# Two attention heads in the row halves of TensorE, banks in rings of three, the causal mask added in the row maximum, loops unrolled

## What was changed

The two heads of a pair are staged in rows 0 to 47 and 64 to 111 of one tile, so that a matmul reads 48 (M) or 50 (E) rows of one half, and consecutive matmuls use different halves. One copy of k serves M and E; v is read in place, with no staged copy. Both M and E have three banks, used in a ring that runs on over all units. TensorE issues two E, two M, and then V. The order of the maxima in a unit is by query tile first, where it was by head first. In the causal cores the mask product is gone: VectorE adds a mask while it takes the maximum, in one instruction. The maxima go out by four small DMAs a unit, where there were two. The loops over the sequences are unrolled on all engines, and GpSimd's small addition ahead of each triangle is gone. The diff, cut:

```diff
-def load_group(eng, b, g, qk_scr, v_pad, staging, staged):
-
-    q_st, kM_st, kE_st, v_st = staging
-    tokens, heads = bass.ts(b, SEQ), slice(GROUP * g, GROUP * (g + 1))
-    q_rows, k_rows = (scr.rearrange("j (d h) t -> (j d) h t", h=HEADS)[:, heads, tokens] for scr in qk_scr)
-    eng.dma_start(q_st[g][0:TERM_ROWS, :, :], q_rows).then_inc(staged[g], 16)
-    eng.dma_start(kM_st[g][0:TERM_ROWS, :, :], k_rows).then_inc(staged[g], 16)
-    eng.dma_start(kE_st[g][0:TERM_ROWS, :, :], k_rows).then_inc(staged[g], 16)
-    eng.dma_start(v_st[g][:, :, :, :], v_pad[:, bass.ts(b, TPS), heads, :]).then_inc(staged[g], 16)
-
-
-def attention8_prep(env, st, cfg, qk_scr, v_pad, staging, staged, part, sent, consts):
+def load_group(eng, b, g, qk_scr, staging, staged):
+
+    q_st, k_st = staging
+    tokens = slice(b * SEQ, (b + 1) * SEQ)
+    q_rows, k_rows = (scr.rearrange("j (d h) t -> (j d) h t", h=HEADS) for scr in qk_scr)
+    for r in range(2):
+        heads, rows = slice(GROUP * g + 2 * r, GROUP * g + 2 * r + 2), slice(HALF_ROWS * r, HALF_ROWS * r + TERM_ROWS)
+        eng.dma_start(q_st[g][rows, :, :], q_rows[:, heads, tokens]).then_inc(staged[g], 16)
+        eng.dma_start(k_st[g][rows, :, :], k_rows[:, heads, tokens]).then_inc(staged[g], 16)
...
+            if mask is not None:
+                nc.vector.memset(mask[:, 0:SEQ - P], 0.0)
+                nc.vector.tensor_copy(mask[:, SEQ - P:SEQ], w["mask"][:, :])
...
-    q_st = [st.sb(f"q_st{s}", [P, GROUP, SEQ], BF16) for s in range(SLOTS)]
-    kM_st = [st.sb(f"kM_st{s}", [P, GROUP, SEQ], BF16) for s in range(SLOTS)]
-    kE_st = [st.sb(f"kE_st{s}", [P, GROUP, SEQ], BF16) for s in range(SLOTS)]
-    v_st = [st.sb(f"v_st{s}", [P, TPS, GROUP, 32]) for s in range(SLOTS)]
-    zeroed = st.sem("zeroed")
+    q_st, k_st = ([st.sb(f"{n}{s}", [P, 2, SEQ], BF16) for s in range(SLOTS)] for n in ("q_st", "k_st"))
     with nc.Block() as block:
         @block.vector
         def _(dve):
-            for tile in (*kE_st, *kM_st[:2]):
-                last = nc.vector.memset(tile[:, :, :].rearrange("p h t -> p (h t)").bitcast(F32), 0.0)
-            last.then_inc(zeroed, 1)
-            dve.wait_ge(zeroed, 1)
-            for tile in kE_st:
-                nc.vector.memset(tile[MAX_ROW:MAX_ROW + M_PARTS, :, :], -1.0)
-
-        @block.gpsimd
-        def _(pool):
-            for tile in (*q_st, *kM_st[2:]):
-                nc.gpsimd.memset(tile[:, :, :].rearrange("p h t -> p (h t)").bitcast(F32), 0.0)
-    return q_st, kM_st, kE_st, v_st
-
-
-def attention8_core(env, st, cfg, qk_scr, v_pad, o_raw, staging, staged, sent, consts):
+            for tile in k_st:
+                for r in range(2):
+                    nc.vector.memset(tile[HALF_ROWS * r + 32:HALF_ROWS * (r + 1), :, :], -1.0)
...
-    E_BANKS, M_BANKS = (4, 2) if causal else (2, 4)
-    FIRST_BANKS = 4
-    T_STEP = 3
-    e_bank, m_bank, o_bank, t_bank = env.bank[0:E_BANKS], env.bank[E_BANKS:E_BANKS + M_BANKS], env.bank[6], env.bank[7]
+    UNITS = BATCH * GROUPS
+    RING = 3
+    e_bank, m_bank, o_bank, t_bank = env.bank[0:3], env.bank[3:6], env.bank[6], env.bank[7]
...
+    def half(r):
+        return slice(HALF_ROWS * r, HALF_ROWS * r + TERM_ROWS)
+
+    def with_max(r):
+        return slice(HALF_ROWS * r, HALF_ROWS * r + TERM_ROWS + M_PARTS)
+
+    def m_step(s):
+        qt, j, r = s // GROUP, s % GROUP // 2, s % 2
+        return qt, j, r, 2 * TPS * r + TPS * j + qt
+
+    def e_step(s):
+        kt, j, r = s // GROUP, s % GROUP // 2, s % 2
+        return kt, j, r, 2 * r + j
+
+    def pe_m(pe, i, s):
+        (qt, j, r, _), g, n = m_step(s), i % GROUPS, STEPS * i + s
         if s == 0:
-            pe.wait_ge(staged[g], 64 * (b + 1))
-
-        if not first:
-            pe.wait_ge(max_done, (GROUPS * b + g) * STEPS + s + 1 - M_BANKS + MAX0)
-        elif STEPS * g + s >= FIRST_BANKS:
-            pe.wait_ge(max_done, g * STEPS + s + 1 - FIRST_BANKS + MAX0)
-        out = first_bank(g, s) if first else m_bank[s % M_BANKS]
-        mm = nc.tensor.matmul(out[:, 0:keys_to(qt)], q_st[g][:, h, qt * P:(qt + 1) * P], kM_st[g][:, h, 0:keys_to(qt)],
-                              start=True, stop=not causal)
-        if causal:
-            mm = nc.tensor.matmul(out[:, qt * P:(qt + 1) * P], identb[:, :], mask[:, :], start=False, stop=True)
-        mm.then_inc(m_ready, 1)
-
-    def pe_t(pe, b, g, first=False):
-        i = GROUPS * b + g
-        pe.wait_ge(max_done, MAX0 + STEPS * i + STEPS)
-        if not first:
+            pe.wait_ge(staged[g], 64 * (i // GROUPS + 1))
+        if n >= RING:
+            pe.wait_ge(max_done, n + 1 - RING)
+        nc.tensor.matmul(m_bank[n % RING][:, 0:keys_to(qt)], q_st[g][half(r), j, qt * P:(qt + 1) * P], k_st[g][half(r), j, 0:keys_to(qt)],
...
+                         start=True, stop=True).then_inc(m_ready, 1)
...
+    def pe_e(pe, i, s):
+        (kt, j, r, _), g, n = e_step(s), i % GROUPS, STEPS * i + s
         if s == 0:
-            pe.wait_ge(m_rows[g], 16 * M_PARTS * (b + 1))
-        pe.wait_ge(exp_done, (GROUPS * b + g) * STEPS + s + 1 - E_BANKS + EXP0)
-        nc.tensor.matmul(e_bank[s % E_BANKS][:, q_from(kt):SEQ], kE_st[g][:, h, kt * P:(kt + 1) * P],
-                         q_st[g][:, h, q_from(kt):SEQ], start=True, stop=True).then_inc(e_ready, 1)
-
-    def pe_v(pe, b, g, kt):
-        i = GROUPS * b + g
+            pe.wait_ge(m_rows[g], 32 * M_PARTS * (i // GROUPS + 1))
+        if n >= RING:
+            pe.wait_ge(exp_done, n + 1 - RING)
+        nc.tensor.matmul(e_bank[n % RING][:, q_from(kt):SEQ], k_st[g][with_max(r), j, kt * P:(kt + 1) * P],
+                         q_st[g][with_max(r), j, q_from(kt):SEQ], start=True, stop=True).then_inc(e_ready, 1)
...
+    def pe_unit(pe, i):
+        for s in range(0, STEPS, 2):
+            for k in range(2):
+                pe_e(pe, i, s + k)
+            if i + 2 < UNITS:
+                for k in range(2):
+                    pe_m(pe, i + 2, s + k)
+            if s == 0 and i + 1 < UNITS:
+                pe_t(pe, i + 1)
+            if s == GROUP - 2 and i:
+                pe_v(pe, i - 1, TPS - 1)
+            if s % GROUP == GROUP - 2 and s >= GROUP:
+                pe_v(pe, i, s // GROUP - 1)
...
+    def dve_max(dve, i, s):
+        (qt, j, r, col), n = m_step(s), STEPS * i + s
+        dve.wait_ge(m_ready, n + 1)
+        src, out = m_bank[n % RING][:, 0:keys_to(qt)], rowmax[i % 2][:, col:col + 1]
+        if causal:
+            nc.vector.tensor_tensor_reduce(out=src, in0=src, in1=mask[:, SEQ - keys_to(qt):SEQ], scale=1.0,
+                                           scalar=-3.0e38, op0=ALU.add, op1=ALU.max, accum_out=out).then_inc(max_done, 1)
+        else:
+            nc.vector.tensor_reduce(out, src, AX.X, ALU.max).then_inc(max_done, 1)
...
+    def dve_unit(dve, i):
         for s in range(STEPS):
-            if with_m:
-                dve_max(dve, *ahead(b, g, 2), s)
-            if s == T_STEP and with_t:
-                dve_split(dve, *ahead(b, g, 1))
-
-    def act_keep(act, b, g):
-        i = GROUPS * b + g
-        act.wait_ge(pv_done, PV0 + TPS * (i + 1))
-        nc.scalar.copy(o_raw[:, g, bass.ts(b, SEQ)], o_bank[:, :]).then_inc(o_kept, 1)
-
-    def act_group(act, b, g):
-        i = GROUPS * b + g
+            if i + 2 < UNITS:
+                dve_max(dve, i + 2, s)
+            if s == 2 and i + 1 < UNITS:
+                dve_split(dve, i + 1)
...
+    def act_unit(act, i):
         for s in range(STEPS):
-            kt, h = divmod(s, GROUP)
-            if h == 0:
-                act.wait_ge(pv_done, TPS * i + kt + 1 - TPS + PV0)
-            act.wait_ge(e_ready, STEPS * i + s + 1)
-            nc.scalar.activation(probs[:, kt, h, q_from(kt):SEQ], e_bank[s % E_BANKS][:, q_from(kt):SEQ], ACT.Exp,
+            (kt, _, _, h), n = e_step(s), STEPS * i + s
+            if s % GROUP == 0 and i:
+                act.wait_ge(pv_done, TPS * (i - 1) + kt + 1)
+            act.wait_ge(e_ready, n + 1)
+            nc.scalar.activation(probs[:, kt, h, q_from(kt):SEQ], e_bank[n % RING][:, q_from(kt):SEQ], ACT.Exp,
                                  scale=scale).then_inc(exp_done, 1)
-            if s == GROUP + 1 and g:
-                act_keep(act, b, g - 1)
-        if g == GROUPS - 1:
-            act_keep(act, b, g)
-
-    def pool_group(pool, b, g):
-
-        i = GROUPS * b + g
+            if s == GROUP + 1 and i:
+                act_keep(act, i - 1)
...
-            nc.gpsimd.tensor_tensor(tock[:, kt:kt + 1], tick[:, :], tick[:, :], ALU.add)
...
+                row = q_st[g][HALF_ROWS * r + MAX_ROW + j:HALF_ROWS * r + MAX_ROW + j + 1, :, :].rearrange("p h (t q) -> p (h t) q", q=P)
+                sp.dma_start(row, m_part[i % 2][2 * TPS * r:2 * TPS * (r + 1), j, :]).then_inc(m_rows[g], 16)
...
-            with pe.Fori(0, LAST) as b:
-                for g in range(GROUPS):
-                    pe_group(pe, b, g)
-            for g in range(GROUPS):
```

(168 more changed lines are left out.)

33 lines of the change are left out of this document (4 added, 29 removed).

## The computation

```python
logits = jnp.einsum('bhqd,bhkd->bhqk', q, k) * scale           # d = 8
logits = logits + (1.0 - mask)[None, None, :, :] * big_neg     # l1a, l2a only: causal
attn = jax.nn.softmax(logits, axis=-1)
out = jnp.einsum('bhqk,bhkd->bhqd', attn, v)
```

## Where the time went without the edit

| what | value |
|---|---|
| median of 3 runs (lowest, highest) | 2485.5 us (2482.68, 2486.5) |
| the profiled execution's own time, and its span | 2485.18 us, 2482.9 us |
| busy over the span: PE, DVE, ACT, POOL | 1950.1, 1794.4, 1009.8, 882.1 us |
| core l1a: first and last exponential start | 807.2, 960.9 us |
| core l1f: first and last exponential start | 1122.6, 1320.6 us |
| core l2a: first and last exponential start | 1562.9, 1716.4 us |
| l1a, mean of a maximum of 128, 256, 384, 512 columns | 285, 419, 556, 683 ns |
| l1a, mean of an exponential of 128, 256, 384, 512 columns | 277, 385, 516, 602 ns |
| l1a, M matmul of 512 columns, mask matmul, means | 402, 226 ns |
| granted PE clock, 807 to 867 us and 1122 to 1222 us | 0.97, 0.98 |
| setting the staging buffers, DVE memsets | 738.7 to 753.7 us |

### Profiler output for the unedited kernel

The page is one execution under the profiler, slowest core; times in us unless marked ns, Lnnn a source line. Parts: engine busy times, 40 slices in busy tenths (PEclk is TensorE's granted clock), DMA queues, the critical chain, the costliest instruction groups (busy, mean ns, idle before and its releaser), DMA issues. The chain is left out here.

```text
span 2482.9 us, 31666 instructions
## 1 busy us (share of the span) xinstructions
PE 1950.1 (79%) x8554; PEld 960.9 (39%) x8554; DVE 1794.4 (72%) x3275; ACT 1009.8 (41%) x1957; POOL 882.1 (36%) x835
## 2 busy tenths in 40 slices
PE   4988988898464996759996884896865888848997
PEld 2433433343252443522223432342641233236775
DVE  4788888886555773278873485784266999969998
ACT  1333433343232663016772101564035666524553
POOL 3566766665111231120000013232001666633443
PEclk8999999999586997579998897998586898858998
DMA  2000000000006450153330006452002000020000
GB/s 84 3 5 5 5 2 5 5 5 1 26 1 159 73 94 13 53 151 62 62 49 10 0 1 167 75 88 33 4 16 51 1 0 0 0 86 1 0 0 18
DMA packets 108078, 87.77 MB, mean 35 GB/s; under 512 B 21446, under 2 KB 102508, under 8 KB 107340
## 3 DMA queue, kind: packets, MB, share of 16 engines
q1 hardware_dynamic: 107404, 86.41, 15.9%
q10 hardware_dynamic: 576, 0.20, 0.0%
HBM read 47.32 MB, written 19.92 MB: 27 GB/s over the span
## 5 line engine op out<-in xcount | busy, mean ns | idle before, releaser
L503 PE MATMUL bank<-stg_kM_st,stg_q_st 128*128 128x512 bf16 (+3 forms) x768 | 255.9, 343 | 67.2 <-PEq L265 55.2
L2182 ACT ACTIVATE l0a_core_probs<-bank 128x512 f32<-128x512 f32 x256 | 152.1, 598 | 324.6 <-PE bank L2095 318.8
L521 PE MATMUL bank<-stg_q_st,stg_kE_st 128*128 128x512 bf16 (+3 forms) x768 | 243.9, 334 | 18.8 <-ACT l1f_core_probs L584 4.9
L1497 POOL TENSOR_TENSOR l3scan_hc<-l3scan_state,l3scan_c_sb 128x512 f32<-128x512 f32 x128 | 162.1, 1269 | 82.1 <-DVE l3scan_state L1479 72.8
L555 DVE TENSOR_REDUCE l1f_core_rowmax<-bank 128x1 f32<-128x512 f32 x256 | 158.7, 680 | 35.8 <-PE bank L503 35.3
L2022 DVE TENSOR_REDUCE l0a_core_rowmax<-bank 128x1 f32<-128x512 f32 x256 | 168.9, 665 | 18.6 <-PE bank L2002 17.1
L1437 PE MATMUL bank<-l3scan_hc,ident 128*128 128x512 f32 x256 | 153.0, 689 | 30.1 <-DVE l3m_zs L1489 21.0
L584 ACT ACTIVATE l1f_core_probs<-bank 128x512 f32<-128x512 f32 x256 | 139.2, 598 | 80.0 <-PE bank L521 80.0
L2212 POOL TENSOR_TENSOR l0a_core_total<-l0a_core_total,l0a_core_probs 128x1024 f32<-128x1024 f32 x64 | 155.0, 2422 | 8.6 <-ACT l0a_core_probs L2182 1.6
L2002 PE MATMUL bank<-l0a_core_k_hi,l0a_core_q_split 128*128 128x512 f32 x256 | 149.8, 594 | 8.2 <-DVE l0a_core_rowmax L2022 5.1
L1479 DVE TENSOR_TENSOR_SCAN l3scan_state<-l3scan_decay,bank 128x512 f32<-128x512 f32 x128 | 153.9, 1208 | 1.5 <-ACT l3scan_decay L1459 1.5
(11 more groups left out here) (509 smaller groups left out, 4538.5 us busy)
## 6 DMA issues: line engine op xcount, KB each, us to landing
l3g_w<-in_l3f_w SPq DMA_DIRECT2D x18, 256.0 KB, 5.6
stg_v_st<-l1a_v_v_pad SPq DMA_DIRECT2D x16, 256.0 KB, 5.1
stg_v_st<-l1f_v_v_pad SPq DMA_DIRECT2D x16, 256.0 KB, 5.0
stg_v_st<-l2a_v_v_pad SPq DMA_DIRECT2D x16, 256.0 KB, 4.9
stg_q_st<-l1a_q_scr SPq DMA_DIRECT2D x16, 192.0 KB, 3.4
stg_kM_st<-l1a_k_scr SPq DMA_DIRECT2D x16, 192.0 KB, 4.3
stg_kE_st<-l1a_k_scr SPq DMA_DIRECT2D x16, 192.0 KB, 4.9
stg_q_st<-l1f_q_scr SPq DMA_DIRECT2D x16, 192.0 KB, 3.5
```

Source lines behind the costliest of these rows:

```text
L503: mm = nc.tensor.matmul(out[:, 0:keys_to(qt)], q_st[g][:, h, qt * P:(qt + 1) * P], kM_st[g][:, h, 0:keys_to(qt)], start=True, stop=not causal)
L521: nc.tensor.matmul(e_bank[s % E_BANKS][:, q_from(kt):SEQ], kE_st[g][:, h, kt * P:(kt + 1) * P], q_st[g][:, h, q_from(kt):SEQ], start=True, ...
L1497: nc.gpsimd.tensor_tensor(hc[n % HC_RING][:, :], state[n % RING][:, :], c_sb[n % RING][:, :], ALU.mult).then_inc(hc_done, 1)
L2182: nc.scalar.activation(probs[p % 2][:, kt, h, :], e_bank[(p + s + (s >= SUM_AT)) % 2][:, :], ACT.Exp, scale=scale).then_inc(exp_done, 1)
```

## A guess before measuring

VectorE's row maxima were taken as the full core's floor, with its waits put down to TensorE. Savings of 25 + 18 + 5 + 3 = 51 us gave 2434 us, between 2402 and 2472 us.

## Timing with the edit

The kernel now needs 2.7% more time.

The changed kernel took 2552.27 us (2544.91 to 2556.62), against 2485.72 us of the kernel before: a ratio of 1.0267 with a 95% interval of 1.0241 to 1.0293. It is 67 us slower; I had forecast 51 us faster.

A forecast was written before the change was run, and what follows sets the result against it.

The forecast's parts named there:

- That TensorE would be relieved: Full core: VectorE's 35.8 us and ScalarE's 80.0 us idle put down to TensorE; three banks and paired products make VectorE nearly dense.
- The causal cores, forecast 9 us less each: Causal cores of layers 1 and 2: about 9 us a unit against 9.6 before, 18 us less for both.
- The feared tie of short maxima to long exponentials: Causal cores: in-order TensorE ties VectorE and ScalarE together, so the longer of each pair counts, 9.4 us a unit before overlap.
- The full core, forecast 25 us less with its start: Layer 1's full core: 11.0 us a unit in place of 12.4, 20 us over 14 units, about 25 with last units and start.
- The price of the fused maximum: Causal cores: VectorE adding the mask while taking the maximum costs little more than the plain reduction, 680 ns for 512 columns.
- the rival: Causal cores: fused maximum at scan pace, 1208 ns for 512 columns; both grow some 40 us, kernel 2530 us; slower 0.08.
- Buffers, loads and loops, forecast 8 us less: Staging buffers: eight memsets of about 0.9 us instead of ten, 5 us less; smaller loads and no loop turns, about 3 us.

## Review

### Why the prediction was wrong

The prediction was 51 us faster, 2434 us; the kernel became 67 us slower, 2552.3 us against 2485.7 us. The main cause is TensorE's clock. With score products that read 48 or 50 rows of the array, where they read all 128 before, most of them zeros, the granted clock stayed at 0.50 (1.2 GHz) all through both causal cores, where it had been 1.00 (2.4 GHz). In the stretch ahead of the first one it was 0.50 already, and it never rose; with full rows it rose within a few us. Each causal core went from 154 to 202 us. With full rows put back, together with the staging they need, and the rest of the change kept, the clock was 1.00, the causal cores took 150 us each and the kernel 2459.3 us, 93 us less than the changed one. With the mask moved to VectorE and the old order, reading 48 and 50 rows instead of 128 took the kernel from 2484.9 to 2754.4 us, at a clock of 0.50 and with TensorE 99% busy.

Point by point:

- **That TensorE would be relieved: this step failed.** The prediction took from the kernel before that TensorE starves the other engines, and that products in row halves, three banks and no mask products free it. It took its times and waits from the old trace, where the clock was 0.97 to 1.00, and never asked what the new shapes do to that clock. The relief is real where the clock is full: two 512-column score products took 0.39 us together, as one did before. At half clock the value products, which still use all rows, took 1.93 us a burst instead of 1.07, and ScalarE and VectorE stood 115.0 and 70.6 us in the first causal core, where they stood 56.8 and 35.7.
- **What the clock went with.** The Trainium skill ("TensorE: Matmul & The Clock Gate", Part 1, "What's actually happening") says that the clock is set by how busy the engine has been recently. The traces of the causal cores don't agree with it as far as busy time shows it: TensorE was busy 38.1 of 40 us at 0.50 with half rows, and 35.5 of 40 us at 1.00 with full rows. The measurement decides: here it was the rows that the score products read that made the difference. Part 3 of that page of the Trainium skill says that products in different row groups run concurrently; the 0.39 us for two agree with that.
- **The causal cores, forecast 9 us less each: 48 us more.** Apart from the clock the term was too large as well, as far as the runs show it. With full rows the rest of the change saves 3 us a core (153.7 to 150.4 us); moving the mask alone saves nearly as much, 153.7 to 151.0 us. With the row halves kept and idle full-row products added, the first causal core ran at 1.00 through the 110 us from 820 us and made 172 exponentials in them, where the kernel before made 176. No run has the row halves at full clock without such added products. The feared tie of short maxima to long exponentials costs 7 us a core at half clock: with the order mixed again the changed kernel took 2539.7 us and its causal cores 195 us, still at 0.50.
- **The full core, forecast 25 us less with its start: 14 us less.** The way up to it became 3.3 us shorter as well. At full clock the sum nearly held: four steps took 2.70 us (1271.89 to 1274.59 us), and over 203 maxima in 142.8 us a unit of 16 took 11.3 us, where 11.0 was forecast and the kernel before took 12.6 (201 in 158.4 us). About 5 us were lost in the first 18 us, when the clock was still 0.50: 19 exponentials were made there, which at the forecast pace take 13 us. The longer units account for some 3 us more. The row halves did part of the work: with full rows four steps took 2.92 us and the core 188.6 us.
- **The price of the fused maximum was right in its likeliest form, and the rival fell.** The forecast let it cost little more than the plain maximum; the strongest rival was the pace of the scan, 1208 ns for 512 columns. The fused instruction took 725 ns for 512 columns, with a read of the accumulator of 141 ns that overlaps; successive ones start 0.64 us apart, against 0.62 us for plain maxima. The kernel did become slower, as the rival had it, but for another reason.
- **Buffers, loads and loops, forecast 8 us less: about right.** Eight memsets took 7.3 us, where ten took 12.5 us of busy time (six of 0.912 and four of 1.765 us): the 5 us of the forecast. The first exponential of the first causal core came 8.5 us earlier, and the ways into the two later cores became 3.3 and 2.8 us shorter; some of this is the start of the cores, which the forecast had in its other terms. No run tells loads, loops and these starts apart.

Two things stay open. The first is what, beside the rows, decides the clock. Half the rows aren't enough for a low clock in every case: in the full core, with pairs of 512-column products, it rose to 1.00 after about 18 us and stayed. And 256 idle products of 128 rows by 128 columns a causal core brought it back to 1.00 there, with 2488.4 us in all; yet in the kernel before, with only the rows of its score products cut to 48 and 66, the 256 mask products of the same size didn't, and the clock was 0.51. The second is whether the pairs would keep a full clock once it was reached in a causal core. Without pairs, a clock that had risen didn't last in the full core: with 48 and 66 rows it was 1.00 in the 40 us from 1370 us and 0.50 from 1430 us on, and with 48 and 50 rows it fell back each time within a few us.

### What to carry to other kernels

Before narrowing the rows that a product reads, look at the granted clock. At full clock a single product of 512 columns took 0.39 us with 48 rows as with 128, so padding with zeros cost it nothing; what it gives up is that two products run at once. Here the padded rows went with a clock of 2.4 GHz and were worth 93 us. A sum made from rows of the old trace is valid only at the old clock; when a change gives TensorE's products other shapes, price the sum at half clock too. If TensorE shows 95% busy or more and the engines behind it stand idle, read the clock column before the order of the work.

### What was not expected of the hardware

- Adding idle full-row products made the changed kernel 64 us faster (2552.3 to 2488.4 us), although TensorE was already the engine that all others waited for.
- A zero row still counts: leaving out rows that hold only zeros took a kernel from 2484.9 to 2754.4 us.
- Where products of 66 and of 48 rows alternate, TensorE is slower even at full clock: 0.32 us from one 512-column product to the next, against 0.23 us where all have 128 rows, and the weight load no longer runs beside the product ahead of it. That kernel took 2910.9 us and 289 us a causal core, against 2754.4 us and 220 us with 48 and 50 rows in one half; but it also kept the mask products on TensorE, so the difference is not the alternation's alone.
